# The next batch's difference attention as single steps inside the causal attention, and expert weights split one matrix at a time

### What does this kernel compute?

```
x = x + L0_xattn(layernorm(x), ctx)    # "difference attention": 77 context keys, two softmaxes
    scores = einsum('bhtd,bsd->bhts', q, k)              # h = 2, head width 128
    p = softmax(scores); p = p[:, 0] - lam * p[:, 1]
    a = p @ (ctx @ Wv.T)                                  # 1024 x 256
    a = a * rsqrt(mean(a * a) + EPS) * (1 - LAMBDA_INIT)
    return a @ Wo.T
x = x + L0_ffn(layernorm(x))
    x = x + causal_attention(ln1(x))                      # "own attention": 16 heads of width 16, 1024 keys
    x = x + token_moe(ln2(x))                             # best 2 of 8 experts, W1 256x1024, W2 1024x256
```

### What was edited?

For batches two to four, the difference attention no longer stands at the batch's start. It is cut into steps (`difference_step`, one function on each of TensorE, ScalarE and VectorE). Up to the softmax they are put among the turned scores of the last causal group of the batch before; the turned weights, outputs, squares and root mean square go into that batch's tail; the output projection ("last") goes into its gate. The first batch takes the same steps one after another, on a ring of eight banks and with fewer `busy` matmuls. Tokens, context and key weights of the next batch are loaded in the third causal group, into the buffers that the second group has left. Those buffers held the two split expert matrices, so one buffer pair is left for experts, and the four matrices of a batch are loaded, split and stored one after another: the first ahead of the q/k projections' evictions, the second behind the first group's maxima, the third in the tail and the fourth behind the gate. The ones beside the values are set by GpSimd, the routing steps stand later in the last group, and X + H is written to H.

```diff
-ROUTE_AT = [(NG - 1, 0), (NG - 1, 1), (NG - 1, 2)]
-NOTED_AT = [(NG - 1, kt, j) for kt in range(3, 7) for j in range(GH)]
+ROUTE_AT = [(NG - 1, 2), (NG - 1, 4), (NG - 1, 5)]
+NOTED_AT = [(NG - 1, kt, j) for kt in range(6, 8) for j in range(GH)]
+def difference_steps(part, ring):
+    steps = {"norm": [("LN",), ("CT",)], "first": [("XN", 0), ("T", 0, 0), ("T", 0, 1), ("K0",), ("V0",)],
+             "second": [("XN", 1), ("T", 1, 0), ("T", 1, 1), ("Q", 0, 0), ("Q", 0, 1)], "third": [("Q", 1, 0), ("Q", 1, 1)],
+             "turn": [("P", NT - 1), ("PT", 0), ("PT", 1)], "out": [("O", m, c) for c in range(2) for m in range(KD)],
+             "squares": [("N", t) for t in range(NT)], "rms": [("RMS",)], "last": [("W", t) for t in range(NT)]}
+    steps.update({f"softmax{t}": [("S", t)] + ([("P", t - 1)] if t else []) for t in range(NT)})
+    return [("A", ring) + step for step in steps[part]]
+ALONE = ["norm", "first", "second", "third"] + [f"softmax{t}" for t in range(NT)] + ["turn", "out", "squares", "rms", "last"]
+AMONG = {(0, 0): ["norm"], (1, 0): ["first"], (2, 0): ["second"], (3, 0): ["third"], (4, 0): ["softmax0"], (4, 2): ["softmax1"], (5, 0): ["softmax2"],
+         (5, 2): ["softmax3"], (6, 0): ["softmax4"], (6, 2): ["softmax5"], (7, 0): ["softmax6"], (7, 2): ["softmax7"]}
...
-def own_attention_steps(route):
+def own_attention_steps(route, more):
...
-    steps += run_ahead(sum(spread[6:]), "S")
+    steps += run_ahead(4, "S")
...
-            n = spread[kt]
+            n = spread[kt] if g + kt else sum(spread[6:]) - 4 + spread[0]
...
+                if more and g + 1 == NG and step[0] == "ST":
+                    for part in AMONG.get((kt, step[3]), []):
+                        steps += difference_steps(part, "SX" if kt > NT // 2 else "S")
...
-    return steps + [("WS", 0), ("WS", 1), ("RINV", NG - 1), ("WS", 2), ("WB", 0), ("WB", 1), ("NB", NG - 1), ("WB", 2), ("WL",)]
+    def among(*parts):
+        return [step for part in parts for step in difference_steps(part, "AQ")] if more else []
+    return steps + among("turn") + [("WS", 0), ("WS", 1)] + among("out") + [("RINV", NG - 1), ("WS", 2), ("WB", 0)] + among("squares", "rms") + [
+        ("WB", 1), ("NB", NG - 1), ("WB", 2), ("WL",)]
...
 def own_attention(L):   # SyncE
...
+                store_expert(1)
...
                 stacks(L, True, 2)
...
+                    if g == 2 and led.batch + 1 < NB:
+                        sp.wait_ge(*of("pe", L, "ST", 1, NT - 1, GH - 1))
+                        sp.wait_ge(*of("pe", L, "PV", 0, NT - 1, 1))
+                        load_tokens(A["x"][b:b + 1], did("ld_next", 0)[0], x_ahead)
+                        load_context(A["ctxT"][b:b + 1], did("ld_next", 1)[0])
...
-                s = claim("S", "K0")
...
-                    busy(s, 2 if t else 30)
+                    busy(s, (1 if t else 8) if alone else 0)
...
 def gate():   # TensorE
                 turn_x("M")
+                if led.batch + 1 < NB:
+                    for step in difference_steps("last", "AQ"):
+                        difference_step("S", *step[2:])
...
 def own_attention(L):   # ScalarE
+                expert_hi(0)
                 q_k_f32(L)
...
+                expert_hi(1)
+                exps(L, own_attention_steps(led.batch > 0, led.batch + 1 < NB))
...
+                    elif step == ("RINV", NG - 1):
+                        expert_hi(2)
...
 for b in range(NB):   # VectorE
-                difference_attention()
+                if b == 0:
+                    difference_attention()
                 norm_twice()
...
-                dve.tensor_tensor(X[:], X[:], H[:], ALU.add).then_inc(*step("M", "xh"))
+                dve.tensor_tensor(H[:], X[:], H[:], ALU.add).then_inc(*step("M", "xh"))
+                if b + 1 < NB:
+                    for s in difference_steps("last", "S"):
+                        difference_step(*s[2:])
                 x_affine("M")
                 gate_out()
+                expert_lo(3)
```

More of the change, by code:

```diff
@@ L557, in _, with load_tokens, load_expert @@
             sp.dma_start(d_ctxw.rearrange("p w n -> p (w n)"), ctx_split.rearrange("p w s n -> p (w s n)")).then_inc(once["st_ctx"], 16)
-            def load_tokens(x, sem):
-                sp.dma_start(H[:], x.rearrange("o (t p) d -> p (o t) d", p=P)).then_inc(sem, 16)
+            def load_tokens(x, sem, to=H):
+                sp.dma_start(to[:, :, :], x.rearrange("o (t p) d -> p (o t) d", p=P)).then_inc(sem, 16)
             def load_context(ctx_, sem):
                 sp.dma_start(CTf[:], ctx_.rearrange("o (k p) c -> p (o k) c", p=P)).then_inc(sem, 16)
-            def load_expert(e, w, sem):
-                sp.dma_start(w_f32[w], A[("exp_W1", "exp_W2")[w]][e]).then_inc(sem, 16)
+            def load_expert(b, i):
+                now, led.batch = led.batch, b
+                sp.dma_start(w_f32, A[("exp_W1", "exp_W2")[i % 2]][2 * b + i // 2]).then_inc(*did("ld_wexp0", i))
+                led.batch = now
             def everyone_on():
@@ L714, in _ @@
                     sp.wait_ge(*of("st_l2", 1))
[L715 to L723, removed]
+                    load_expert(0, 0)
+                sp.wait_ge(*of("dve", "A", "x", NT - 1))
+                sp.dma_start(stack_q[1][48:MROW], A["c_qs"][:, 1]).then_inc(*did("ld_const", 0))
+                sp.wait_ge(*of("pe", "A", "W", NT - 1))
+                sp.dma_start(stack_k[1][48:MROW + 2], A["c_ks"][:, 1]).then_inc(*did("ld_const", 1))
+                store_expert(0)
+                load_expert(b, 1)
                 own_attention("B0")
@@ L1024, in own_attention @@
                     bias_rows(s[:, 0:D], L + "v", P).then_inc(*did("pe", L, "v", t))
-                steps = own_attention_steps(led.batch > 0)
+                steps = own_attention_steps(led.batch > 0, led.batch + 1 < NB)
                 ring = {s[1:]: n % NPC for n, s in enumerate(s for s in steps if s[0] == "ST")}
@@ L1028, in own_attention @@
                     kind = step[0]
+                    if kind == "A":
+                        led.batch += 1
+                        difference_step(*step[1:])
+                        led.batch -= 1
+                        continue
                     g = step[1] if len(step) > 1 else None
@@ L1100, in own_attention, with difference_step @@
                         output_last(L, NG - 1, ON, Wp[:, pi["B0p"]])
[L1102 to L1107, removed]
-                s = claim("S", "K0")
[L1109 to L1119, removed]
-                    busy(s, 2 if t else 30)
-                    if t == 0:
-                        pe.wait_ge(*of("dve", "A", "kp0"))
-                        pe.wait_ge(*of("dve", "A", "qlo", 1))
+            def difference_step(ring, kind, *i):
+                alone = ring == "AF"
+                if kind in ("LN", "CT", "XN", "P", "RMS"):
+                    return
+                s = claim(ring, "A", kind, *i)
+                if kind == "T":
+                    c, k = i
+                    busy(s, (0 if c + k else 16) if alone else 0)
+                    for t in range(4 * c, 4 * c + 4):
+                        pe.wait_ge(*of("dve", "A", "xn", t))
+                        mm = pe.transpose(s[:, t % 4 * P:(t % 4 + 1) * P], XN_ahead[:, t, k * P:(k + 1) * P], identf[:])
+                elif kind == "K0":
+                    pe.wait_ge(*of("dve", "ctlo"))
+                    if led.batch:
+                        pe.wait_ge(*of("ld_kvw", batch=led.batch - 1))
+                    for k in range(KD):
+                        mm = split3(s[:, 0:TC], context_key("A0k", k, 0, P), parts(CT, k), k == 0, k == KD - 1)
+                elif kind == "V0":
+                    for k in range(KD):
+                        mm = split3(s[0:TC, 0:D], parts(CT, k), context_key("A0v", k, 0, D), k == 0, k == KD - 1)
+                elif kind == "Q":
+                    c, h = i
+                    pe.wait_ge(*of("dve", "A", "xlo", c, 1))
+                    for k in range(KD):
+                        mm = split3(s, wflat("A0q", h)(k), parts(XT, k, slice(c * CH, (c + 1) * CH)), k == 0, k == KD - 1)
+                elif kind == "S":
+                    t, = i
+                    busy(s, (1 if t else 8) if alone else 0)
+                    pe.wait_ge(*of("dve", "A", "kp0"))
+                    pe.wait_ge(*of("dve", "A", "qlo", t // 4, 1))
@@ L1144, in difference_attention @@
-                for t in range(NT):
-                    s = claim("S", "A", "N", t)
-                    split3(s[:, 0:D], (AT0[0:TC, 0, t * P:(t + 1) * P], AT0[0:TC, 1, t * P:(t + 1) * P]),
-                           (VP0[0:TC, 0, :], VP0[0:TC, 1, :]), True, True).then_inc(*did("pe", "A", "N", t))
-                for t in range(NT):
-                    s = claim("S", "A", "W", t)
-                    if t == 0:
-                        busy(s, 4)
-                        pe.wait_ge(*of("dve", "A", "olo", 1))
+                elif kind == "PT":
+                    c, = i
```

(165 more changed lines are left out.)

229 lines of the change are left out of this document (85 added, 144 removed).

### What did one profiled run look like?

How to read it: one execution, slowest core, us unless ns; L and a number is a source line. 1 busy time by engine, 2 the same in 40 slices (tenths; PEclk the granted TensorE clock), 3 DMA queues, 4 the chain that set the end, 5 groups by cost and what they waited for, 6 DMA issues and landing times. The chain is left out here.

```text
span 3876.2 us, 54753 instructions
## 1 busy us (share of the span) xinstructions
PE 3332.1 (86%) x21126; PEld 1819.3 (47%) x21126; DVE 2318.9 (60%) x5078; ACT 1532.6 (40%) x2367; POOL 458.7 (12%) x335
## 2 busy tenths in 40 slices
PE   7898898898886699997898978898888978879988
PEld 5434434434434588884453334453244632344532
DVE  7775675775765466664725676435757256663457
ACT  5354254354353244443433325423335242354332
POOL 0000001001003244440000220000400002200013
PEclk9899899899998899998998989998999999989989
DMA  7303204204206877763103220113021032201130
GB/s 281 85 10 128 63 10 137 53 10 144 47 10 118 231 224 227 229 202 61 39 1 40 61 55 12 29 29 72 1 63 32 1 44 56 56 12 28 29 72 12
DMA packets 197736, 292.18 MB, mean 75 GB/s; under 512 B 88228, under 2 KB 154422, under 8 KB 180344
## 3 DMA queue, kind: packets, MB, share of 16 engines
q1 hardware_dynamic: 180453, 268.10, 26.5%
q0 software_dynamic: 17024, 20.53, 2.6%
HBM read 210.02 MB, written 77.23 MB: 74 GB/s over the span
## 5 line engine op out<-in xcount | busy, mean ns | idle before, releaser
L927 PE MATMUL ps<-ternary_W,ident 128*128 128x512 f16 x2124 | 630.4, 410 | 56.6 <-SPq L571 13.3
L2159 DVE TENSOR_REDUCE max_parts<-ps 128x1 f32<-128x512 f32 (+3 forms) x608 | 375.3, 657 | 122.1 <-PE ps L1048 72.7
L1912 POOL TENSOR_TENSOR arena<-arena 128x640 f32<-128x640 f32 x108 | 176.6, 1635 | 1924.0 <-ACT arena L1829 1923.4
L927 PEld LDWEIGHTS ps<-ternary_W,ident 128*128 128x128 f16 x2124 | 211.5, 104 | 353.3 <-issue 97.6
L1588 ACT ACTIVATE arena<-ps 128x1024 f32<-128x1024 f32 (+7 forms) x368 | 229.5, 651 | 268.2 <-PE ps L1068 191.6
L2081 DVE CAST arena<-arena 128x256 f16<-128x256 f32 (+2 forms) x424 | 160.3, 378 | 279.5 <-ACT arena L1753 154.9
L1657 ACT ACTIVATE arena<-ps 77x1024 f32<-77x1024 f32 x192 | 190.6, 1017 | 208.4 <-PE ps L1236 205.7
L1753 ACT ACTIVATE arena<-ps,arena 128x256 f32<-128x256 f32 x312 | 148.1, 475 | 259.6 <-PE ps L879 246.6
L2613 DVE TENSOR_REDUCE max_parts<-ps 128x1 f32<-128x512 f32 x256 | 166.9, 687 | 135.9 <-PE ps L1445 135.1
L2083 DVE TENSOR_TENSOR arena<-arena 128x256 f16<-128x256 f32 (+2 forms) x424 | 236.8, 558 | 14.6
L1829 ACT ACTIVATE arena<-ps 128x1024 f32<-128x1024 f32 x128 | 130.7, 1024 | 249.1 <-PE ps L1461 249.1
(11 more groups left out here) (453 smaller groups left out, 7675.5 us busy)
## 6 DMA issues: line engine op xcount, KB each, us to landing
arena<-scr_expert_weights SPq DMA_DIRECT2D x52, 1024.0 KB, 7.5
k_stack<-scr_expert_weights SPq DMA_DIRECT2D x26, 1024.0 KB, 7.7
q_stack<-scr_q SPq DMA_DIRECT2D x108, 128.0 KB, 3.9
scr_q<-arena SPq DMA_DIRECT2D x48, 256.0 KB, 2.4
k_stack<-scr_q SPq DMA_DIRECT2D x72, 128.0 KB, 4.7
butterflied_W_exp<-in_exp_W SPq DMA_DIRECT2D x8, 1024.0 KB, 5.8
butterflied_W_con_turned<-in_exp_W SPq DMA_DIRECT2D x8, 1024.0 KB, 8.6
scr_expert_weights<-q_stack SPq DMA_DIRECT2D x8, 1024.0 KB, 4.4
```

The source lines that it names most:

```text
L927: pe.matmul(s[:, 0:CH], ident[:], Wq1[:, 0, 0:CH], start=True, stop=True)
L1912: pool.tensor_tensor(total, p, total if kt > 1 else q, ALU.add).then_inc(*did("pool", "F3", "PA", h, kt))
L2159: dve.tensor_reduce(parts_by_head[:, j:j + heads, t, c], slot(L, "S", g, u)[:, 0:heads * n].rearrange("p (h n) -> p h n", n=n), AX, ALU.ma ...
```

### How fast was the old version?

| | |
|---|---|
| median of 3 runs | 3875.5 us (3867.43 to 3881.1) |
| profiled execution | 3878.12 us |
| its span | 3876.2 us |
| TensorE busy | 3332.1 us (86%) |
| VectorE busy | 2318.9 us (60%) |
| ScalarE busy | 1532.6 us (40%) |
| GpSimd busy | 458.7 us (12%) |
| matmuls of `busy` (L927) | 630.4 us, 2124 of them |
| mean granted TensorE clock | 0.934 |

### Faster or slower?

| | before | changed |
|---|---|---|
| median | 3876.47 us (6 runs) | 3862.06 us (6 runs) |
| range | 3867.43 to 3885.87 | 3858.58 to 3865.99 |
| span of the profiled execution | 3876.2 us | 3860.7 us |
| TensorE busy | 3332.1 us | 3262.1 us |
| matmuls of `busy` | 2124, 630.4 us | 1801, 553.7 us |

A forecast was written before the change was run, and what follows sets the result against it. No single engine bounds it: difference attention is a chain through VectorE, TensorE and ScalarE. Removing 3 x 45.4 = 136 us, less 3 x 16 = 48 us back, gains 88 us: 3788 us, 3745 to 3838 us 8 times in 10.

The forecast's parts named there:

- The chain removed: Difference attention at the start of batches two to four: 45.4 us each, overlapped by no other stage, 136 us removed.
- The last group: Last causal group, taking the inserted steps up to the softmax: an estimated 9 us a batch added.
- The tail: Tail after the last causal group, stretched by inserted turned weights, outputs and squares: an estimated 5 us a batch added.
- The expert splits: VectorE passes of 2.29 us as before, one now behind the first group's maxima: an estimated 2 us a batch added.
- The first batch: Its own difference attention, still run ahead of its groups: little gain forecast, no figure given.
- The rival of the prediction: Inserted steps delay exponentials; 45.4 us paid inside the group, splits add 5 us: 15 us lost, about 3890 us; slower 0.06.

### Why was the prediction right and wrong?

**The main cause.** Taking the difference attention off the batch's start did free what was forecast, and the last causal group took most of it back. From a batch's gate to the next batch's double norm the changed kernel needs 3.6 us, before 54.2, 54.3 and 52.1; less the 6.8 us a batch by which the output tiles lengthen the gate stage, 129.6 us are saved over three batches. The last group of those three batches grew by 79.4 us. When the kernel before got the same work of TensorE and ScalarE in these groups, with no wait in it, they grew by 48.3 us: three fifths of the growth are the work itself, for which the group had no room at the places where it was put. Of the 129.6 us saved, the last groups took back 79.4, the tails 27.9 and the stretches ahead of the last groups 19.4.

**The chain removed: right.** The prediction took 45.4 us off three times, 136 us; measured 129.6.

**The last group: this step failed.** It read busy shares as room, "TensorE has 3.4 us of room ... and ScalarE fills up", and charged 9 us a batch. Measured: 23.5, 27.1 and 28.8 us, 26.5 on average. The group was never bound by one engine. Before, TensorE was busy for 25.1 of its 30.9 us and ScalarE for 20.6, and the rest wasn't free time of either: a turned score waits for the exponential two scores earlier to free its bank, and an exponential waits for its score. The waits of the second batch's last group, before (engine, line and what it waited for; us in total, times, longest us), show both directions:

```profile
PEld ps L1068 <- ACT arena L1588: 10.2, 13, 1.7
...
PEld ps L1068 <- ACT k_stack_context L1588: 5.0, 8, 0.8
...
ACT arena L1588 <- PE ps L1070: 4.1, 5, 1.3
ACT arena L1588 <- PE ps L1068: 3.0, 3, 1.9
ACT k_stack_context L1588 <- PE ps L1068: 3.0, 4, 1.1
```

Work put into either engine's order delays the other. With the matmuls alone added to the kernel before (10.1 us), the groups grew by 6.6 us on average; with ScalarE's work alone (10.8 us of busy time, two loads of its function tables of 1.28 us among it), by 6.7; with both by 16.1. VectorE's added work was not tried by itself. Had idle time been room, both would have fitted into TensorE's 25.1 + 10.1 = 35.2 us, 4.3 more than the group's 30.9.

**A wait not seen.** The prediction put nothing for the next batch's loads. SyncE issues the next tokens and the context only behind its wait for the last group's maxima, so the norm step stood in the engines' order ahead of its data: VectorE idled 7.3 to 7.6 us, ScalarE held its exponentials back, and TensorE idled for 8.0 us in the first batch (ScalarE there, after):

```profile
303.47 1.28 ACT L1577 ACT_TABLE_LOAD   x1
309.27 0.30 ACT L1577 ACTIVATE ln_std<-ln_mean_var,eps_zero_minus_magic 128x8 f32<-128x8 f32 x1 [4.52 <-DVE ln_mean_var L2186]
309.48 0.32 ACT L1757 ACTIVATE k_stack_context<-context_f 128x154 f16<-128x154 f32 x1
309.81 1.28 ACT L1636 ACT_TABLE_LOAD   x1
311.11 1.02 ACT L1636 ACTIVATE k_stack_context<-ps 128x1024 f32<-128x1024 f32 x1
```

Issuing the loads ahead of that wait shortened the groups by 5.0 us on average. With 16.1 us of work, 21.1 of the 26.5 us are accounted for, if the two add up. The other 5.4 us were not isolated; in the second batch's last group the trace has two waits of ScalarE for the softmax maxima, the longer 4.0 us, behind the routing of the batch before, which stands later in the group than it did.

**The clock: ruled out as the main cause.** In the first batch's last group the mean granted clock fell from 0.94 to 0.84 of full speed, with 12 us at 0.50, which is 1.2 GHz. With 34 matmuls without use in TensorE's idle stretch it was 0.94 again, and the group lasted 54.2 us as against 54.4; over the three batches that change shortened the groups by 4.3 us of the 79.4 that they had grown.

**The tail: mis-sized.** Charged 5 us a batch, measured 7.3, 10.3 and 10.3. In the timeline of VectorE the normalisation of the last group comes right behind the root mean square of the inserted attention, for which VectorE waits 5.2 us:

```profile
366.84 2.29 DVE L2174 SCALAR_TENSOR_TENSOR butterflied_W_con_turned<-butterflied_W_exp,butterflied_W_con_turned 128x2048 f16<-128x2048 f32 x1 [0.85 <-ACT butterflied_W_con_turned L1618]
374.32 0.20 DVE L2250 RECIPROCAL small_work<-small_work 128x8 f32<-128x8 f32 x1 [5.18 <-ACT small_work L1797]
374.56 0.17 DVE L2252 TENSOR_SCALAR small_work<-small_work 128x8 f32<-128x8 f32 x1
374.76 1.22 DVE L2302 TENSOR_TENSOR arena<-arena,ps 128x1024 f32<-128x1024 f32 x1
```

That this order sets the tail is argued from these lines and wasn't run. Moving the inserted outputs ahead of the own output projection made the tail 1.6 to 2.4 us longer, so that order is not the cause.

**The expert splits: mis-sized, as far as is known.** The prediction charged 2 us in three batches; the stretch from the double norm to the last group, where the first two splits and their transfers now stand, grew by 19.4 us over all four. The prediction also said that no other stage overlaps the 45.4 us of the chain. Before, two of the four splits of a batch lay inside them on VectorE, and they had to go elsewhere:

```profile
378.51 2.29 DVE L2094 SCALAR_TENSOR_TENSOR q_stack<-butterflied_W_exp,q_stack 128x2048 f16<-128x2048 f32 x1 [0.49 <-ACT q_stack L1570]
380.72 2.29 DVE L2094 SCALAR_TENSOR_TENSOR k_stack<-butterflied_W_con_turned,k_stack 128x2048 f16<-128x2048 f32 x1
```

The fourth batch, which gets no inserted attention, shows the growth best: 5.8 us more up to its first exponential. There the store and the load of an expert matrix, one each of 1024 KB, stand ahead of the own attention's spills in SyncE's order, and TensorE waits 3.9 us for a stack, 0.3 us before (waits after, from that batch's double norm to its first maximum):

```profile
DVE max_parts L2278 <- PE ps L1083: 8.0, 1, 8.0
...
PEld ps L1080 <- DMA k_stack<-scr_k: 3.9, 1, 3.9
```

That the splits and their transfers are the cause is argued from these lines; no run took it apart.

**The first batch: missed.** "Little" was forecast; fewer `busy` matmuls (37 instead of 90 in its difference attention, by the program) and the finer steps come with a gain of 7.2 us, nearly all that the trace shows in phase 0. Part of it may be spread: in three more kernels with the same code up to there it was 2.9 to 7.2 us. The rival of the prediction, the chain paid in full inside the group, came close to what happened, though what came back lay in three places, 26.5 us a batch in the group, 9.3 in the tail and 4.8 ahead of the group, and 16.1 us a batch of it came back with the work alone, without the waits.

### What carries over to other kernels?

Where two engines take turns, the idle share of each is the other's time and not room; price a step put there at the added work of both engines, or try it first with work that waits for nothing. A step that needs a load has to stand behind the load's place in its own queue too: look at what the issuing engine waits for ahead of it. Cut both traces at the same instructions before judging a change; here stages with unchanged code differed by 7.7 us between the two kernels, half of the measured gain, and by 17 us between the changed kernel and one of its variants.

### What did the runs show of the hardware?

A square root of 0.30 us among the exponentials brought two table loads of 1.28 us. With the loads of the next batch issued earlier, so that ScalarE waited for nothing there, the first load began 0.02 us behind the exponential, the square root began 1.30 us after that load (304.41 against 303.11 us) and the next exponential 1.29 us after the second (306.24 against 304.95). The Trainium skill ("ScalarE: Activation LUTs", What ACT_TABLE_LOAD costs) states about 1283 ns for the load, with which the trace agrees, and about 2.66 us for a whole switch with its drain; the trace has 1.3 us, and the measurement decides.

A mean granted clock of 0.94 in place of 0.84 changed a stretch of 54 us, with TensorE busy for 38 to 43 us of it, by 0.2 us.
